# Spreading looked-up ids by transfers from device memory, with own look-up banks and one units buffer, in a DLRM tower

### What is the reference?

```python
e = jnp.stack([tbl_0[ids[:, 0]], ..., tbl_25[ids[:, 25]]], axis=1)       # [2048, 26, 128]
combined = jnp.concatenate([dense[:, None, :], e], axis=1)               # [2048, 27, 128]
interactions = jnp.einsum('bnd,bmd->bnm', combined, combined)
flat = interactions[:, TRIU_I, TRIU_J]                                   # 351 pairs
h = jnp.concatenate([dense, flat, dense], axis=1)                        # [2048, 607]
h = jnp.maximum(h @ W1 + b1, 0.0)                                        # 512
h = jnp.maximum(h @ W2 + b2, 0.0)                                        # 256
y = h @ W3                                                               # 1
```

### What was edited?

The host gives the ids of the nine hot tables as one row for each group (int32, the values unchanged). GpSimd copies them to a tensor in device memory as fp16. SyncE then loads each group's ids with two transfers, of five and of four tables, each of which reads one row of device memory into all 125 partitions. VectorE reads its ids from there. TensorE's spreading matmuls, the selector and the bank for ids are gone; `hot_ps` has two banks, and the look-ups no longer share one with the MLP. There is one `units` buffer in place of two, so the first copy of a group waits for the store of the group before, and the third piece of the first layer's weights lands in the scratch buffer once the first piece is split. `ids_sb` holds only the gathered tables' ids.

```diff
-        hot_ids_sb = sb("hot_ids_sb", [PAIR_ROWS, PAIR * GROUP], F16)
-        selector = sb("selector", [PAIR_ROWS, PAIR_ROWS], F16)
+        hot_ids_sb = sb("hot_ids_sb", [HOT_P, 2, PART, GROUP], F16)
-        units = sb("units", [P, 2, UNITS, GROUP_BLOCKS], F32)
+        units = sb("units", [P, UNITS, GROUP_BLOCKS], F32)
...
-        hot_ids_ps = ps("hot_ids_ps", [P, 512])
-        hot_ps = ps("hot_ps", [P, 512])
+        hot_ps = ps("hot_ps", [P, 2, 512])
...
         def hot_bank(n):
-            return hot_ps[:, 0:GROUP] if n % 2 == 0 else mlp_ps[:, 1, 0:GROUP]
+            return hot_ps[:, n % 2, 0:GROUP]
...
+            def load_hot_ids(g, part):
+                tables_of = PARTS[part]
+                if g >= 1:
+                    sp.wait_ge(one_hot_ready, HOT * (g - 1) + tables_of[-1] + 1)
+                of_group = short_ids[g:g + 1, tables_of[0] * GROUP:(tables_of[-1] + 1) * GROUP]
+                sp.dma_start(hot_ids_sb[:, part, 0:len(tables_of), :].rearrange("p k b -> p (k b)"),
+                             of_group.to_broadcast([HOT_P, len(tables_of) * GROUP])).then_inc(hot_ids_loaded[part], 16)
...
             load_hot_table(0)
             load_hot_table(1)
+            sp.wait_ge(ids_shortened, 16)
+            load_hot_ids(0, 0)
+            load_hot_ids(0, 1)
...
             load_dense(1)
+            load_hot_ids(1, 0)
             sp.wait_ge(lo_split, HOT)
             for c in range(CHUNKS):
+                if c == 2:
+                    sp.wait_ge(weights_lo, 1)
                 sp.dma_start(pieces[c][0], w1_units.rearrange("(p c) h -> c p h", c=CHUNKS)[c]).then_inc(pieces_loaded, 16)
+            load_hot_ids(1, 1)
...
                 if g + 2 < GROUPS:
                     load_dense(g + 2)
+                    load_hot_ids(g + 2, 0)
                 pack(g, g % 2, packed_raw)
+                if g + 2 < GROUPS:
+                    load_hot_ids(g + 2, 1)
...
-            nc.gpsimd.dma_start(hot_ids_sb[:, :], hot_ids).then_inc(hot_ids_loaded, 16)
+            nc.gpsimd.dma_start(short_ids, hot_ids).then_inc(ids_shortened, 16)
...
                 act.wait_ge(gram_ready, ROUNDS * g + r + 1)
-                nc.scalar.copy(unit_slot(buf, r, 0, UNITS), gram_slot(r, HALF, N)).then_inc(late_copied, 1)
+                if r == 0 and g >= 1:
+                    act.wait_ge(units_stored, 16 * g)
+                nc.scalar.copy(unit_slot(r, 0, UNITS), gram_slot(r, HALF, N)).then_inc(late_copied, 1)
...
-                if k % PAIR == 0:
-                    dve.wait_ge(hot_ids_ready, k // PAIR + 1)
-                ids = hot_ids_ps[0:HOT_P, None, k % PAIR * GROUP:(k % PAIR + 1) * GROUP]
+                g, n = k // HOT, k % HOT
+                part = 0 if n < PART else 1
+                if n == PARTS[part][0]:
+                    dve.wait_ge(hot_ids_loaded[part], 16 * (g + 1))
+                ids = hot_ids_sb[:, part, n - PARTS[part][0], None, :]
...
-            def broadcast_ids(pair):
-                if pair >= 1:
-                    pe.wait_ge(one_hot_ready, PAIR * pair)
-                ids_bank["next"] = None
-                nc.tensor.matmul(hot_ids_ps[0:HOT_P, :],
-                                 selector[:, pair:pair + 1].to_broadcast([PAIR_ROWS, HOT_P]), hot_ids_sb[:, :],
-                                 start=True, stop=True).then_inc(hot_ids_ready, 1)
...
-                if n % 2 == 1 and odd_bank["stages"]:
-                    pe.wait_ge(mlp_copied, odd_bank["stages"])
...
-                if m % 2 == 1:
-                    pe.wait_ge(hot_copied, odd_bank["tables"])
```

More of the change, by code:

```diff
@@ L66 @@
 RING = 2
-PAIR = 2
-PAIR_ROWS = HOT * GROUPS // PAIR
+PART = -(-HOT // 2)
+PARTS = [range(0, PART), range(PART, HOT)]
 HALF = N // 2
@@ L104, with dlrm_tower @@
 FIRST_STEPS = "H0 Q0 H1 Q1 H2 H3 Q2 H4 H5 Q3 H6 H7 Q4 E0 H8".split()
-def dlrm_tower(nc, dense_t, ids, hot_ids, row_numbers, tables, w1_dense, w1_again, w1_units, b1, w2, b2, w3, identity, late_rows, bounce, y):
+def dlrm_tower(nc, dense_t, ids, hot_ids, row_numbers, tables, w1_dense, w1_again, w1_units, b1, w2, b2, w3, identity, late_rows, bounce, short_ids, y):
     ctx = ExitStack()
@@ L130, in dlrm_tower @@
         b2_sb = sb("b2_sb", [P, H2_CHUNKS], F32)
-        ids_sb = sb("ids_sb", [P, TILE_COUNT, TABLES], I32)
+        ids_sb = sb("ids_sb", [P, TILE_COUNT, GATHERED], I32)
         rows = sb("rows", [P, TILES, GATHERED, P], F32)
         dense_sb = sb("dense_sb", [P, 2, GROUP], F32)
-        hot_ids_sb = sb("hot_ids_sb", [PAIR_ROWS, PAIR * GROUP], F16)
-        selector = sb("selector", [PAIR_ROWS, PAIR_ROWS], F16)
+        hot_ids_sb = sb("hot_ids_sb", [HOT_P, 2, PART, GROUP], F16)
         row_numbers_sb = sb("row_numbers_sb", [HOT_P, HOT_STEPS], F32)
@@ L168, in dlrm_tower @@
         landing = [scratch[:, 0:2, :].rearrange("p c b -> p (c b)"), scratch[:, 2:4, :].rearrange("p c b -> p (c b)"),
-                   units[:, 1].rearrange("p k q -> p (k q)")[:, 0:H1]]
+                   scratch[:, 0:2, :].rearrange("p c b -> p (c b)")]
         w1d_sb, w1a_sb = landing[0], landing[1]
@@ L188, in dlrm_tower @@
         lo_split = sem("lo_split")
-        hot_ids_loaded = sem("hot_ids_loaded")
-        selector_ready = sem("selector_ready")
-        hot_ids_ready = sem("hot_ids_ready")
+        ids_shortened = sem("ids_shortened")
+        hot_ids_loaded = [sem("first_part_loaded"), sem("second_part_loaded")]
         one_hot_ready = sem("one_hot_ready")
@@ L269, in embed_target, with unit_slot @@
             return embed_t[:, embed_slot(g, t2), :, f[0]:f[-1] + 1].rearrange("p b n -> p n b")
-        def unit_slot(buf, r, first, last):
-            return units[:, buf, first:last, r * ROUND_BLOCKS:(r + 1) * ROUND_BLOCKS].rearrange("p k q -> p q k")
+        def unit_slot(r, first, last):
+            return units[:, first:last, r * ROUND_BLOCKS:(r + 1) * ROUND_BLOCKS].rearrange("p k q -> p q k")
         block = ctx.enter_context(nc.Block())
@@ L301, in pack @@
                 sp.wait_ge(early_copied, ROUNDS * (g + 1))
-                sp.dma_start(bounce, units[:, buf].rearrange("p k q -> p (k q)")).then_inc(units_stored, 16)
+                sp.dma_start(bounce, units[:, :, :].rearrange("p k q -> p (k q)")).then_inc(units_stored, 16)
                 sp.wait_ge(units_stored, 16 * (g + 1))
@@ L373, in gather @@
                             rows[:, t2, f - 1, :], None, tables[table],
-                            bass.IndirectOffsetOnAxis(ids_sb[:, tile, table:table + 1], 0)).then_inc(gathered[t2][u], 16)
-            nc.gpsimd.dma_start(hot_ids_sb[:, :], hot_ids).then_inc(hot_ids_loaded, 16)
+                            bass.IndirectOffsetOnAxis(ids_sb[:, tile, f - 1:f], 0)).then_inc(gathered[t2][u], 16)
+            nc.gpsimd.dma_start(short_ids, hot_ids).then_inc(ids_shortened, 16)
             for tile in range(TILE_COUNT):
@@ L475, in weights_upper @@
                 if n < CHUNKS:
-                    act.wait_ge(pieces_loaded, 16 * CHUNKS)
+                    act.wait_ge(pieces_loaded, 16 * max(n + 1, 2))
                 elif n == CHUNKS:
@@ L511, in early_columns @@
                 rows_taken = late_sb[:, None, :].to_broadcast([P, ROUND_BLOCKS, HALF])
-                nc.vector.copy_predicated(unit_slot(buf, r, 1, UNITS), rows_taken, gram_slot(r, 0, HALF)).then_inc(
+                nc.vector.copy_predicated(unit_slot(r, 1, UNITS), rows_taken, gram_slot(r, 0, HALF)).then_inc(
                     early_copied, 1)
@@ L586, in _ @@
             dve.wait_ge(const_loaded, 16 * 2)
-            nc.vector.tensor_copy(selector[:, :], identity_sb[0:PAIR_ROWS, 0:PAIR_ROWS]).then_inc(selector_ready, 1)
             make_one_hot(0)
@@ L612, in _ @@
         def _(pe):
-            odd_bank = {"tables": 0, "stages": 0}
-            ids_bank = {"next": None}
             def transposes(g, buf, t2, u):
@@ L627, in transposes @@
                 last.then_inc(transposed, 1)
-            def broadcast_ids(pair):
-                if pair >= 1:
-                    pe.wait_ge(one_hot_ready, PAIR * pair)
-                ids_bank["next"] = None
-                nc.tensor.matmul(hot_ids_ps[0:HOT_P, :],
-                                 selector[:, pair:pair + 1].to_broadcast([PAIR_ROWS, HOT_P]), hot_ids_sb[:, :],
-                                 start=True, stop=True).then_inc(hot_ids_ready, 1)
             def look_up(g, n):
                 k = g * HOT + n
-                spread_next_ids()
                 pe.wait_ge(one_hot_ready, k + 1)
@@ L647, in look_up @@
                     pe.wait_ge(lo_split, n + 1)
-                if n == 0 and k >= 1:
+                if n == 0 and k >= 1 and HOT % 2 == 1:
                     pe.wait_ge(hot_copied, k)
@@ L662, in look_up @@
                 last.then_inc(hot_ready, 1)
[L663 to L671, removed]
             def gram(g, buf, t2, n, first):
@@ L704, in mlp @@
                 pe.wait_ge(mlp_copied, MLP_USES * g + need + 1)
-                if m % 2 == 1:
```

(13 more changed lines are left out.)

### What did one profiled run look like?

How to read it: one execution, slowest core, us unless ns; L and a number is a source line. 1 busy time by engine, 2 the same in 40 slices (tenths; PEclk the granted TensorE clock), 3 DMA queues, 4 the chain that set the end, 5 groups by cost and what they waited for, 6 DMA issues and landing times.

```text
span 530.5 us, 13472 instructions
## 1 busy us (share of the span) xinstructions
PE 378.1 (71%) x6164; PEld 334.0 (63%) x6164; DVE 261.2 (49%) x203; ACT 183.5 (35%) x281; POOL 267.5 (50%) x277
## 2 busy tenths in 40 slices
PE   3773135777868595876959595876959596798847
PEld 3662024666757485876848485876848485797737
DVE  5992013745725463554645463554545455564411
ACT  2442011342415243342515243341415234354523
POOL 6777736565544557453555557453554647400000
PEclk9988557776969698796979698796969899799988
DMA  8913202232211131112211131122211231101010
GB/s 218 251 48 109 55 25 51 57 95 79 72 41 42 41 101 46 36 52 66 65 42 50 42 102 46 36 53 66 66 36 37 60 101 41 36 14 66 2 65 1
DMA packets 19047, 33.28 MB, mean 63 GB/s; under 512 B 5989, under 2 KB 11857, under 8 KB 18992
## 3 DMA queue, kind: packets, MB, share of 16 engines
q0 software_dynamic: 8768, 17.88, 13.3%
q1 hardware_dynamic: 10224, 14.55, 9.2%
HBM read 28.77 MB, written 3.68 MB: 61 GB/s over the span
## 4 chain that ended last, share of the span: by engine, by line
PE 64%; issue 23%; DVE 7%; ACT 2%; DMA 1%; another core or an unknown queue 1%; SPq 0%; DVEq 0%
PE hot_ps L659 16%; PE gram_ps L689 14%; PE mlp_ps L659 10%; PE transpose_ps L626 7%; DVE one_hot L523 5%; PE mlp_ps L695 5%; PE mlp_ps L696 4%; PE mlp_ps L697 4%; PE hot_ids_ps L635 3%; PE mlp_ps L732 1%; DVE units L512 1%; DMA rows<-bounce 1%; ACT embed_t L390 1%; DMA bounce<-units 0%
## 5 line engine op out<-in xcount | busy, mean ns | idle before, releaser
L372 POOL DMA_INDIRECT rows<-table,ids_sb x272 | 266.6, 980 | 196.8 <-PE transpose_ps L626 125.1
L523 DVE TENSOR_TENSOR one_hot<-hot_ids_ps,row_numbers_sb 125x2048 fp32r<-125x2048 f32 x72 | 165.7, 2303 | 181.1 <-PE hot_ids_ps L635 154.7
L689 PE MATMUL gram_ps<-embed_t 128*27 128x27 f32 x4096 | 77.1, 204 | 117.7 <-issue 110.7
L689 PEld LDWEIGHTS gram_ps<-embed_t 128*27 128x27 f32 x4096 | 59.6, 116 | 138.0 <-issue 133.2
L659 PE MATMUL hot_ps<-one_hot,table_hi 125*128 125x256 f32 x320 | 99.9, 338 | 6.1 <-issue 6.1
L659 PE MATMUL hot_ps<-one_hot,table_lo 125*128 125x256 f32 x320 | 94.7, 322 | 0.0
L659 PEld LDWEIGHTS hot_ps<-one_hot,table_hi 125*128 125x128 f32 x320 | 75.9, 237 | 8.0 <-issue 8.0
L659 PEld LDWEIGHTS hot_ps<-one_hot,table_lo 125*128 125x128 f32 x320 | 75.4, 236 | 0.0
L659 PE MATMUL mlp_ps<-one_hot,table_hi 125*128 125x256 f32 x256 | 65.3, 293 | 5.3 <-issue 3.9
L439 ACT COPY units<-gram_ps 128x224 f32<-128x224 f32 x32 | 17.7, 554 | 138.7 <-PE gram_ps L689 138.5
L659 PE MATMUL mlp_ps<-one_hot,table_lo 125*128 125x256 f32 x256 | 63.1, 284 | 0.0
(11 more groups left out here) (70 smaller groups left out, 387.9 us busy)
## 6 DMA issues: line engine op xcount, KB each, us to landing
rows<-table,ids_sb POOLq DMA_INDIRECT x272
embed_t<-table SPq DMA_DIRECT2D x8, 448.0 KB
bounce<-units SPq DMA_DIRECT2D x8, 448.0 KB
scratch<-bounce SPq DMA_DIRECT2D x7, 378.0 KB
dense_sb<-dense_t SPq DMA_DIRECT2D x8, 128.0 KB
scratch<-w SPq DMA_DIRECT2D x1, 512.0 KB
scratch<-w_units SPq DMA_DIRECT2D x2, 252.0 KB
scratch<-table SPq DMA_DIRECT2D x1, 448.0 KB
```

Of the source, the lines that this page charges most:

```text
L372: nc.gpsimd.indirect_dma_start(rows[:, t2, f - 1, :], None, tables[table], bass.IndirectOffsetOnAxis(ids_sb[:, tile, table:table + 1], 0)) ...
L523: nc.vector.tensor_tensor(one_hot[:, k % RING], ids.to_broadcast([HOT_P, HOT_STEPS, GROUP]), row_numbers_sb[:, :, None].to_broadcast([HOT_ ...
L689: last = nc.tensor.matmul(gram_ps[32 * s:32 * s + N, r % 2, q * N:(q + 1) * N], embed_t[:, slot, b, :], embed_t[:, slot, b, :], start=True ...
```

### How fast was the old version?

| | us |
|---|---|
| median of 3 runs | 536.99 |
| lowest, highest | 533.49, 539.2 |
| the profiled execution | 532.46 |
| its span | 530.5 |
| PE busy (TensorE) | 378.1 (71%) |
| DVE busy (VectorE) | 261.2 (49%) |
| ACT busy (ScalarE) | 183.5 (35%) |
| POOL busy (GpSimd) | 267.5 (50%) |
| chain of waits: PE, issue, DVE | 64%, 23%, 7% |
| chain of waits: `hot_ids_ps` matmuls, L635 | 3% |
| bytes moved by transfers | 33.28 MB, mean 63 GB/s |
| 160 to 220 us: DMA share, rate | 0.20, 54 GB/s |
| 0 to 20 us: DMA share, rate | 0.91, 230 GB/s |

### Faster or slower?

Run time went down by 3.9%.

| | before | after |
|---|---|---|
| median, us | 535.81 (10 runs, 531.21 to 540.53) | 517.81 (10 runs, 509.63 to 527.59) |
| the profiled execution, us | 532.46 | 519.22 |
| its span, us | 530.5 | 517.4 |
| PE busy | 378.1 | 366.2 |
| POOL busy | 267.5 | 365.2 |

The ratio is 0.9609, with a 95% interval of 0.9542 to 0.9676. It is taken over the runs that lie within 1.5% of each kernel's fastest, 7 of the 10 before and 4 of the 10 after, and so lies a little under the ratio of the medians (0.966). The last rows are read from the timeline; for the last one, (485.5 - 135.6) / 6 = 58.3 and (473.2 - 136.5) / 6 = 56.1.

What follows compares the result with a forecast made beforehand. The prediction took TensorE, working through its queue in order, to bound the kernel. Its terms: 537 - 16 (matmuls) - 7 (banks and look-up waits) + 4 (start and weight piece) = 518 us, range 506 to 531 us.

Steps and rivals of the forecast that it cites:

- 36 spreading matmuls off TensorE, -16 us: On TensorE's chain of waits: removing 36 spreading matmuls, at 0.35 to 0.62 us each, saves 16 us, the main term.
- Own banks, -5 us, and 2 us for fewer waits of look-ups: TensorE's 5.1 us of MLP-stage waits for ScalarE end; half the look-ups' 3.9 and 0.9 us one-hot waits go; together -7 us.
- The 110.7 us of gaps inside the gram rounds stay as they are: TensorE's gaps in the steady groups' gram rounds, without a releaser, were left unchanged because the change does not touch that instruction stream.
- The rival, that more transfers stretch those gaps (541 us): If TensorE's gram-round gaps await transfers, 576 KB more a group stretches 110.7 us by a fifth: about 541 us; chance 0.06 slower.
- Nothing for GpSimd: The forecast's sum had no term for slower GpSimd gathers.
- The start, +3 us: At the start, ids through device memory come 4 to 5 us later; VectorE wins back some 2 us; net +3 us.
- The single units buffer and the third weight piece, about +1 us: The single units buffer costs nothing between groups; the third weight piece waits for the first split, about 1 us.

### Why the prediction came out in time but not in its parts

The prediction said 518 us (506 to 531), and the kernel took 517.81, against 535.81 before. Its direction and time held; its parts only in part, and that they added up to the right time is partly luck.

**The main cause of the gain is that the look-ups got banks of their own.** With the bank shared between odd look-ups and odd MLP stages, and its two waits, put back alone, the changed kernel took 539.07 us, the time of the kernel before (ratio 1.0001, 0.9944 to 1.0058). So without own banks, taking the matmuls off TensorE earned nothing. With own banks and 36 such matmuls put back, it took 529.03 us (ratio 0.9802, 0.9714 to 0.9890): own banks alone are worth 2.0% of the time, some 10.6 us, with an interval of 1.1 to 2.9%. The matmuls that left TensorE are the second cause, 11.2 us, and only beside own banks.

The prices must not be added. The banks are worth 21.3 us (539.07 - 517.81) where the matmuls are gone and about 10.6 where they are not, so 21.3 and 11.2 count one part twice. Taken in turn, 10.6 us for the banks and then some 10 for the matmuls (0.9802 to 0.9609), they make the 3.9% that was gained. All of these kernels but the one before have the later start in them.

- *36 spreading matmuls off TensorE, -16 us.* Likely too large, and taken as if it stood alone. The forecast took each at its step on the chain of waits, 0.35 to 0.62 us. With 36 such matmuls put back ahead of the look-ups and their own banks kept, the kernel took 11.2 us more, or 0.31 us each, with an uncertainty of some 6 us. With the shared bank the same removal earned nothing that could be measured.
- *Own banks, -5 us, and 2 us for fewer waits of look-ups.* This is the term that was mis-sized: 5 us for what measured 10.6 us with the matmuls in place and 21.3 us without them. The 5.1 us were six waits of TensorE before MLP stages, for which the trace names no releaser; with most gathers left out the same six are named, and they wait for ScalarE's copy out of the bank, as the prediction had it. But that list shows only what ended last. The bank had a second wait, of odd look-ups for the MLP stage in it, which showed 0.5 us before; with the bank shared and the ids no longer made by TensorE it came to 10.2 us in nine waits of up to 4.2. Where only the first two of sixteen tiles are gathered and used for all, the bank costs 12.1 us (373.95 against 361.81 us); beside the full gathers, 21.3. Why the gathers add the other 9 us was not isolated. GpSimd's waits for transposes and without a named releaser are 26.9 us with the shared bank and 15.1 with own banks, which fits a loop in which TensorE and GpSimd hold each other up, but no run cuts that loop alone. Of the 2 us for look-ups' waits, most came from a row of 3.9 us that names no releaser either. That these were waits for one-hots was a guess, and the changed kernel has 50.8 us without a releaser ahead of look-ups.
- *The 110.7 us of gaps inside the gram rounds stay as they are.* Wrong. They come with GpSimd's gathers. When SyncE loads the same number of rows and bytes from the fifth tile on, they fall to 17.6 us and the kernel before takes 418.33 us. In the changed kernel they were 35.7 us in gram rounds and 50.8 ahead of look-ups. The prediction was lucky here: gathers slowed and gaps inside the gram rounds shrank at once, and where this could be tried, with the shared bank, the two together left the time as it was.
- *The rival, that more transfers stretch those gaps (541 us).* Refuted by the same run for transfers that SyncE issues, as the new ones are: there its queue moved 27.93 MB in place of 14.55 with hardly a gap.
- *Nothing for GpSimd.* Missed. The comparison with both operands in SBUF holds up the gathers, 980 to 1339 ns, 267 to 364 us busy. With the shared bank it cost nothing measurable: 539.07 us with slow gathers and 537.62 with fast ones, after one operand of the comparison was moved back to PSUM. With own banks this was not tried. There 34 gathers a group at 1.34 and 0.30 us are 55.7 us, and a group took 56.1: GpSimd is near its own limit, and the next saving on TensorE may find little room. The profiled executions fit this. From the kernel before to the changed one the end of the last gather moved only from 465.3 to 462.5 us; what TensorE still had to do after it shrank from 65.2 to 54.9 us.
- *The start, +3 us.* Net about right, through two misses. The first look-up came 8.2 us later, not 4 to 5, as the ids landed at 13.5 us; by the first gram round 1.9 us of it were left (47.3 against 49.2). Between the two TensorE was busy for 26.0 of 38.4 us before and for 22.7 of 32.1 us after.
- *The single units buffer and the third weight piece, about +1 us.* Not tried alone. In the changed kernel with two tiles gathered, which has both, TensorE was busy for 40.00 of 40 us from 180 to 220 us, so in the steady groups the buffer costs nothing there.

### What carries over to other kernels?

A bank that two producers share costs both of their waits, and a list of idle time shows only the one that ends last now; once another wait is removed, the hidden one takes its place, so price a shared buffer by undoing it. Before an operand moves from PSUM to SBUF, see whether the VectorE instruction then has two SBUF operands while GpSimd gathers. And gaps without a releaser on a busy engine should be laid beside the other engines' timelines before they are taken as fixed.

### What did the hardware show?

During long runs of GpSimd's indirect gathers TensorE comes to trickle, and it is at full rate again 1.5 to 2.0 us after the last one (in the steady groups of the kernel before). The trickle begins some way into the run: gathers from 229.2 us on, full rate until 235.1, then single matmuls until 243.4. In this kernel the gathers are worth more than 100 us (535.81 against 400.6 us with two tiles gathered, 418.33 with the rows loaded by SyncE). By which path is not shown. The profile's instruction queue moves 49 packets of 0.80 MB in all. The Trainium skill, "Runtime: NRT & Kernel Launch", section "Instruction fetch mechanics", says that each engine refills its instruction memory in 16 KiB blocks through a DMA queue of its own; 0.80 MB in 49 packets agrees with the size, and no run here shows that the gaps are such refills. A packet that is slow in transfer does not explain them: none of the 49 in the kernel before took over 1.6 us. One that was in transfer when a run of gaps began, at 265.98 us, took 1.0 us, while the gaps went on to 274.0 us.

The clock follows: in the kernel before, over the gram round with the gap, from 234.6 to 244.7 us, the granted clock was 0.72 of full speed. From 244.7 to 249.0 us it was 0.50, the 1.2 GHz level, and the look-up there went at 0.41 us a matmul in place of 0.28. With two tiles gathered it was 1.00, the 2.4 GHz level, from 180 to 220 us.
